# The first two steps of a data-chosen feed-forward layer, laid out ahead of the loops that walk its steps

## The diff under test

The first two steps are written out in a straight line ahead of the nest on SyncE, ScalarE, VectorE and TensorE. Each reads the code of its step (`look_ahead`), and one branch (`enter_step`) goes on into the straight step if the code says "feeds, does not attend", else to the nest. The code of step 1 is read in the midst of step 0 by ScalarE, VectorE and TensorE. The nest follows the straight steps, and its step number is counted on from a register `base`. In the straight steps a wait no longer raises the counter `loop_passed`, as its value is a constant there. TensorE's branch hint in the nest is dropped.

```diff
+        AHEAD = 2
+        def look_ahead(eng, k, active, op, ahead):
+            eng.wait_ge(ctrl_ready, k + 1)
+            eng.reg_load(op, best8_i[0:1, 0:1])
+            best = eng.snap(op, min_val=0, max_val=NOPS - 1)
+            done = eng.snap(active, min_val=4, max_val=4 * NB + 7)
+            at = (best * ROWS + (done >> 2) - 1).with_bounds(min_val=0, max_val=TABLE - 1)
+            eng.reg_load(ahead, next_step[0:1, bass.ds(at, 1)])
+            return best
+        def enter_step(eng, name, k, active, ahead, base):
+            code = eng.snap(ahead, min_val=0, max_val=4 * NB + 3)
+            eng.reg_mov(base, k)
+            eng.br_cmp(code & 3, 2, on_true=f"{name}_step{k}", on_false=f"{name}_others", comp_op="IS_EQ")
+            nc.switch_bb(f"{name}_step{k}")
+            eng.reg_mov(active, ahead)
+            return code
+        def other_steps(eng, name, base, root):
+            eng.reg_mov(base, AHEAD)
+            eng.br(f"{name}_others")
+            nc.switch_bb(f"{name}_others", parent=root)
...
-        def every_step(nest, eng, active, op):
+        def every_step(nest, eng, active, op, base):
+            first = eng.snap(base, min_val=0, max_val=AHEAD)
             i = 0
             for count in LEVELS:
                 i = i * count + nest.enter_context(eng.Fori(0, count))
                 nest.enter_context(eng.If_ne(active, 0))
+            i = i + first
             hold(eng, ctrl_ready, i + 1)
...
             eng.wait_ge(s_, value)
-            eng.sem_inc(loop_passed, 1)
+            if not isinstance(value, int):
+                eng.sem_inc(loop_passed, 1)
...
+            for k in range(AHEAD):                 # SyncE
+                best = look_ahead(sp, k, active, op, ahead)
+                code = enter_step(sp, "sp", k, active, ahead, base)
+                at = place_of(best, code)
+                first_weights(k, at)
+                sp.sem_inc(dma_fa, N_STEP)
+                other_weights(k, at)
+                sp.reg_mov(taken, SUMS * k + (SUMS + SUM_FREE))
+            other_steps(sp, "sp", base, root)
...
-            far = pe.mark_branch_hint_location()
...
+            look_ahead(pe, 0, active, op, ahead)   # TensorE
+            root = nc.cur_bb
+            for k in range(AHEAD):
+                enter_step(pe, "pe", k, active, ahead, base)
+                pe.sem_inc(attn_pe, ATTN_PE)
+                pe.wait_ge(normed, 2 * 4 + 1)
+                feed_first(k)
+                feed_wide(k)
+                if k + 1 < AHEAD:
+                    look_ahead(pe, k + 1, active, op, ahead)
+                feed_out(k)
+            other_steps(pe, "pe", base, root)
             with ExitStack() as nest:
-                i = every_step(nest, pe, active, op)
+                i = every_step(nest, pe, active, op, base)
                 code, attends, feeds = step_flags(pe, active)
-                pe.br_cmp(attends, 0, on_true="pe_keeps", on_false="pe_attends", comp_op="IS_EQ").branch_hint(far)
+                pe.br_cmp(attends, 0, on_true="pe_keeps", on_false="pe_attends", comp_op="IS_EQ")
```

More of the change, by code:

```diff
@@ L643, in step_registers, with first_registers @@
             return active, op
-        def every_step(nest, eng, active, op):
+        AHEAD = 2
+        def first_registers(eng, name):
+            ahead = eng.alloc_register(name + "_ahead")
+            base = eng.alloc_register(name + "_base")
+            return ahead, base
+        def look_ahead(eng, k, active, op, ahead):
[19 more added lines that the diff above has]
+            first = eng.snap(base, min_val=0, max_val=AHEAD)
             i = 0
@@ L756, in _, with place_of, first_weights @@
             active, op = step_registers(sp, "sp")
+            ahead, base = first_registers(sp, "sp")
             taken = sp.alloc_register("sp_taken")
             sp.reg_mov(taken, SUM_FREE)
+            def place_of(best, code):
+                return sp.snap((best + NOPS * NB - (code >> 2) * NOPS).with_bounds(min_val=0, max_val=STEPS - 1))
+            def first_weights(i, at):
+                hold(sp, ffn_pe, FFN_PE * i + 1)
+                dst, src = step_weight(w1_4, "ffn_w1", at)
+                sp.dma_start(dst, src).then_inc(dma_f, 16)
+                sp.dma_start(b1_row, step_row("ffn_b1", at)).then_inc(dma_f, 16)
+                dst, src = step_weight(w2_first, "ffn_w2", at, 1)
+                sp.dma_start(dst, src).then_inc(dma_g, 16)
+                sp.dma_start(b2_row, step_row("ffn_b2", at)).then_inc(dma_g, 16)
@@ new lines, in other_weights @@
+            def other_weights(i, at):
+                with nc.allow_non_contiguous_dma("small biases"):
+                    hold(sp, ffn_act, FFN_ACT * i + 1)
+                    hold(sp, ffn_dve, FFN_DVE * i + DVE_FREE)
+                    sp.dma_start(b1_4, step_vector("ffn_b1", at, 1)).then_inc(dma_b1, 16)
+                    hold(sp, ffn_pe, FFN_PE * i + PE_FREE)
+                    dst, src = step_weight(w2_4, "ffn_w2", at, 1)
+                    sp.dma_start(dst, src).then_inc(dma_w2b, 16)
+                    hold(sp, ffn_act, FFN_ACT * i + ACT_FREE)
+                    hold(sp, summed, SUMS * i + SUM_FREE)
+                    sp.dma_start(b2_4, step_vector("ffn_b2", at, G)).then_inc(dma_b2, 16)
@@ L759, in _ @@
+            root = nc.cur_bb
[8 more added lines that the diff above has]
+            other_steps(sp, "sp", base, root)
             with ExitStack() as nest:
-                i = every_step(nest, sp, active, op)
+                i = every_step(nest, sp, active, op, base)
@@ L761, in _ @@
                 code, attends, feeds = step_flags(sp, active)
                 best = sp.snap(op, min_val=0, max_val=NOPS - 1)
-                at = sp.snap((best + NOPS * NB - (code >> 2) * NOPS).with_bounds(min_val=0, max_val=STEPS - 1))
+                at = place_of(best, code)
                 with sp.If(feeds > 0):
[L765 to L771, removed]
+                    first_weights(i, at)
@@ L780, in _ @@
                         sp.sem_inc(dma_fa, N_STEP)
[L781 to L799, removed]
+                with sp.If(feeds > 0):
+                    other_weights(i, at)
+                with sp.Else():
+                    hold(sp, ffn_act, FFN_ACT * i + 1)
+                    hold(sp, ffn_dve, FFN_DVE * i + DVE_FREE)
+                    sp.sem_inc(dma_b1, 16)
+                    hold(sp, ffn_pe, FFN_PE * i + PE_FREE)
+                    sp.sem_inc(dma_w2b, 16)
+                    hold(sp, ffn_act, FFN_ACT * i + ACT_FREE)
+                    hold(sp, summed, SUMS * i + SUM_FREE)
+                    sp.sem_inc(dma_b2, 16)
                 sp.reg_mov(taken, SUMS * i + (SUMS + SUM_FREE))
             sp.wait_ge(filled, FILLED["sum"])
-            sums = sp.snap(taken, min_val=SUM_FREE, max_val=SUMS * ALL_LEVELS + SUM_FREE)
+            sums = sp.snap(taken, min_val=SUM_FREE, max_val=SUMS * (ALL_LEVELS + AHEAD) + SUM_FREE)
             for h in range(2):
@@ L1315, in _, with feed_first, feed_wide, feed_out @@
             active, op = step_registers(act, "act")
+            ahead, base = first_registers(act, "act")
+            def feed_first(i):
+                hold(act, first_pe, 2 * i + 1)
+                nc.scalar.activation(hid_first, first_hid, ACT.Relu).then_inc(first_act, 1)
+                hold(act, dma_b1, 16 * i + 16)
+            def feed_wide(i, h):
+                hold(act, ffn_pe, FFN_PE * i + PE_FREE + h + 1)
+                nc.scalar.activation(wide_out(h, 0), wide_in(h, 0), ACT.Relu, bias=b1_4).then_inc(ffn_act, 1)
+            def feed_out(i):
+                hold(act, dma_b2, 16 * i + 16)
+                act.wait_ge(filled, FILLED["sum"])
+                for h in range(2):
+                    hold(act, ffn_pe, FFN_PE * i + PE_FREE + 3 + h)
+                    if h == 1:
+                        hold(act, summed, SUMS * i + SUM_FREE + 2)
+                    nc.scalar.activation(h4[:, half(h)], bank(4 * h), ACT.Identity, bias=b2_4).then_inc(ffn_act, 1)
+            look_ahead(act, 0, active, op, ahead)
+            root = nc.cur_bb
+            for k in range(AHEAD):
+                enter_step(act, "act", k, active, ahead, base)
+                act.sem_inc(attn_act, ATTN_ACT)
+                feed_first(k)
+                feed_wide(k, 0)
+                if k + 1 < AHEAD:
+                    look_ahead(act, k + 1, active, op, ahead)
+                feed_wide(k, 1)
+                feed_out(k)
+            other_steps(act, "act", base, root)
             with ExitStack() as nest:
-                i = every_step(nest, act, active, op)
+                i = every_step(nest, act, active, op, base)
                 code, attends, feeds = step_flags(act, active)
@@ L1338, in _ @@
                 with act.If(feeds > 0):
[L1339 to L1351, removed]
+                    feed_first(i)
+                    feed_wide(i, 0)
+                    feed_wide(i, 1)
+                    feed_out(i)
```

(107 more changed lines are left out.)

## What the kernel has to compute

```python
def step(h, p):
    op = jnp.argmax(h[0, 0, :NOPS])
    ...                                   # y: attention with the weights of op
    h = jnp.where(p['am'][op], y, h)
    z = jax.nn.relu(h @ p['w1'][op] + p['b1'][op]) @ p['w2'][op] + p['b2'][op]
    h = jnp.where(p['fm'][op], z, h)
    return (h, None)
out, _ = jax.lax.scan(step, x, xs)        # xs: weights and masks, 33 rows
```

## Where the time went without the edit

| | us |
|---|---|
| median of 3 runs | 584.97 (583.07 to 586.34) |
| span of the profiled execution | 583.1 |
| TensorE busy | 408.5 |
| VectorE busy | 466.4 |
| last variance matmul ahead of the layer (L2085) begins | 542.16 |
| first step: column matmul (L2582) begins | 548.13 |
| second step: column matmul (L2582) begins | 566.05 |
| last ScalarE instruction of the second step (L1351) begins | 576.86 |

### Its profile

The page is one execution under the profiler, slowest core; times in us unless marked ns, Lnnn a source line. Parts: engine busy times, 40 slices in busy tenths (PEclk is TensorE's granted clock), DMA queues, the critical chain, the costliest instruction groups (busy, mean ns, idle before and its releaser), DMA issues.

```text
span 583.1 us, 8815 instructions
## 1 busy us (share of the span) xinstructions
PE 408.5 (70%) x3268; PEld 202.2 (35%) x3276; DVE 466.4 (80%) x582; ACT 197.1 (34%) x226; POOL 342.7 (59%) x304
## 2 busy tenths in 40 slices
PE   6785854748767776776777788999663897556534
PEld 2462312313222222222222334567542444443211
DVE  1999999699999999999999833899977455996213
ACT  2656894313333333333333134330102106212212
POOL 5766201749998998999799724187787630051100
PEclk8978986679999999999999999975557898557765
DMA  8650023646565565555554000000000000000001
GB/s 274 212 147 7 5 82 84 148 105 151 152 172 142 158 166 153 142 168 155 156 156 118 0 3 12 1 2 2 2 2 2 5 19 1 1 2 2 10 11 37
DMA packets 29837, 46.19 MB, mean 79 GB/s; under 512 B 18456, under 2 KB 19900, under 8 KB 28764
## 3 DMA queue, kind: packets, MB, share of 16 engines
q1 hardware_dynamic: 27356, 45.15, 28.5%
q0 software_dynamic: 2368, 0.37, 0.5%
q10 hardware_dynamic: 64, 0.00, 0.0%
HBM read 43.60 MB, written 1.11 MB: 77 GB/s over the span
## 4 chain that ended last, share of the span: by engine, by line
DVE 27%; PE 22%; issue 15%; POOL 10%; ACT 2%; DMA 0%; DVEq 0%; SPq 0%; PEld 0%; POOLq 0%; PEldq 0%; ACTq 0%
DVE hC L1605 10%; PE ps L2207 5%; PE ps L2085 3%; DVE hst L1584 3%; POOL dBu L945 3%; PE ps L2413 2%; POOL work L1026 2%; POOL work L1031 2%; PE ps L2590 2%; DVE work L1584 2%; POOL work L1015 1%; DVE work L1874 1%; PE ps L2293 1%; PE ps L2610 1%; PE ps L2325 1%
## 5 line engine op out<-in xcount | busy, mean ns | idle before, releaser
L1220 ACT ACTIVATE ps<-work,a_neg 128x1020 f32<-128x1020 f32 x64 | 71.2, 1115 | 151.8 <-DVE hst L1584 99.1
L2223 PE MATMUL ps<-hC,ident 128*128 128x512 f32 x256 | 122.2, 600 | 0.0
L1584 DVE TENSOR_TENSOR_SCAN hst<-ps,dBu 128x1024 f32<-128x1024 f32 x43 | 98.2, 2283 | 2.6 <-POOL dBu L945 2.5
L2207 PE MATMUL ps<-late,pick_state 96*128 96x512 bf16 x128 | 40.3, 398 | 65.3 <-DVE hC L1605 64.0
L929 POOL DMA_INDIRECT hit<-in_L_attn_edge_values,tab_i x64 | 64.6, 1010 | 31.3 <-DMA hit<-in_L_attn_edge_values,tab_i 19.1
L945 POOL TENSOR_TENSOR dBu<-work,dA 128x1024 f32<-128x1024 f32 x32 | 75.4, 2357 | 10.4 <-DMA dA<-b_rows_all 4.0
L2223 PEld LDWEIGHTS ps<-hC,ident 128*128 128x128 f32 x256 | 49.4, 193 | 43.2 <-issue 34.9
L945 POOL TENSOR_TENSOR dBu<-work,b_sb 128x1024 f32<-128x1024 f32 x16 | 39.6, 2476 | 39.5 <-DVE dA L1513 37.2
L1605 DVE TENSOR_TENSOR hC<-hst,ps 128x1024 f32<-128x1024 f32 x43 | 51.4, 1196 | 1.8 <-PE ps L2207 1.8
L1584 DVE TENSOR_TENSOR_SCAN work<-ps,dBu 128x1024 f32<-128x1024 f32 x21 | 48.0, 2283 | 1.4 <-POOL dBu L945 1.3
L2207 PEld LDWEIGHTS ps<-late,pick_state 96*128 96x128 bf16 x128 | 7.9, 99 | 116.8 <-DVE hC L1605 113.6
(11 more groups left out here) (382 smaller groups left out, 808.3 us busy)
## 6 DMA issues: line engine op xcount, KB each, us to landing
dA<-b_rows_all SPq DMA_DIRECT2D x64, 256.0 KB, 4.1
b_sb<-b_rows_all SPq DMA_DIRECT2D x32, 256.0 KB, 4.0
work<-b_rows_all SPq DMA_DIRECT2D x32, 256.0 KB, 4.0
work<-in_L_attn_edge_index SPq DMA_DIRECT2D x6, 1024.0 KB, 6.5
dA<-in_L_attn_edge_index SPq DMA_DIRECT2D x1, 1024.0 KB, 5.3
dBu<-in_L_attn_edge_index SPq DMA_DIRECT2D x1, 1024.0 KB, 8.7
hit<-in_L_attn_edge_values,tab_i POOLq DMA_INDIRECT x64, 3.1
late<-work SPq DMA_DIRECT2D x12, 64.0 KB, 2.0
```

Source lines behind the costliest of these rows:

```text
L1220: nc.scalar.activation(dst[:, :, 1:], src[:, :, 1:], ACT.Exp, scale=a_neg[:, n:n + 1]).then_inc(dA_sb, 1)
L1584: V.tensor_tensor_scan(h_buf[i % 3], dA_ps[k], dBu[:, k, :], 0.0, ALU.mult, ALU.add).then_inc(scan_done, 1)
L2207: last = T.matmul(bank(2 + h), pick_state[:, n, :, :].rearrange("p v i -> p (v i)"), parts[:, j * NT + h * HALF:j * NT + (h + 1) * HALF], ...
L2223: last = T.matmul(bank(6 + h), ident[:, :], hC[:, i % 2, h * HALF:(h + 1) * HALF], start=False, stop=(n == S - 1))
```

## A guess before measuring

TensorE's sequencer was taken to set the end where the change acts. The terms -7.8 - 1.8 + 0.5 + 0.3 sum to -8.8 us, so 576.2 us, range 573.0 to 580.0.

## Timing with the edit

Run time went down by 1.5%.

The kernel takes 576.37 us after the change (median of 4 runs, 574.57 to 576.76), against 585.19 us before it (median of 4, 583.07 to 586.34): a ratio of 0.9848, with a 95% interval of 0.9824 to 0.9871. The profiled execution after the change took 576.08 us as a run, and its span is 574.4 us. The spans differ by 8.7 us, the medians by 8.8 us. One run of the kernel before (601.15 us) and one of the experiment with matmuls of zeros (597.22 us) ran in a slower state: all ratios leave them out, and without its slow run that experiment's median is 585.32 us in place of 585.68.

What follows compares the result with a forecast made beforehand.

Steps and rivals of the forecast that it cites:

- Main cause: Between the two steps: without TensorE's walk, the second step begins on the landing of bias b1, 7.8 us less.
- The way into the first step: Ahead of the first step: TensorE's smaller walk after the bias has landed goes away, about 1.8 us less.
- The reads inside the predecessor: Amid step 0: reading the code of step 1 there may hold up the narrowing matmuls, 0.5 us more.
- The tail: Kernel end: TensorE's walk out starts at the outermost loop, one more iteration, one jump back less: 0.3 us more.
- a rival: Straight-step branch costs TensorE the old walk: 6.67 us stay, walk out adds some 2.2, 587.2 us; slower: chance 0.04.

## Looking back

### Why the prediction came out as it did

The change took the kernel from 585.19 to 576.37 us; 576.2 us (573.0 to 580.0) had been forecast. The main cause was the one forecast: TensorE no longer walks back through its loops between the two steps, which is worth 7.94 us. That the time was met so closely is luck: one term was mis-sized by +3.4 us and one of -4.65 us was left out, smaller misses came to -1.0 us, and the work ahead of the layer happened to end 2.36 us later in the profiled execution.

**Main cause: right.** The prediction said that TensorE's sequencer, walking back through the loop and past the attending body, held the second step back, and that without the walk the step would begin on the landing of its bias, 7.8 us sooner. The stretch from the start of the narrowing matmuls (those by w2, the last of a step) to the second step shrank by 7.94 us, from 11.81 to 3.87 us, and the first matmul of that step now begins 0.14 us after the landing. With TensorE alone put back into the loops, the stretch was 11.20 us and the time 584.70 us, that of the kernel before; with TensorE alone straight it was 3.90 us.

How much of the walk is the attending body was not in the prediction. In the kernel before, with nothing changed but TensorE's attending body emptied (code that is passed over with these inputs), the stretch is 5.61 us and the time 576.38 us. So 6.2 us of the walk go with this long body. The blocks of instructions fetched in the stretch go with it too: four in the kernel before and with TensorE alone put back into the loops, none with the body emptied or TensorE straight. That the walk waits for these fetches is likely, but not shown. What makes up the remaining 1.7 us between 5.61 and 3.87 us was not tried apart. The Trainium skill (Advanced Engine Details and Errata, section Control Flow Timing) gives about 51 ns for a branch and 108 ns for a compare with a branch. No run here times one branch alone; the walk measured here is far longer than a few such instructions.

**The way into the first step: right, slightly small.** From the last variance matmul ahead of the layer to the first matmul of the first step, 1.8 us less was forecast and 2.20 us less was measured (5.97 to 3.77 us), again down to the landing of the bias.

**The reads inside the predecessor: a cost that did not come.** For reading the code of the second step in the midst of the first, 0.5 us was set against the gain. The narrowing matmuls started no later, and reading the code behind the first step instead made the time 577.24 us with the same short stretch between the steps (3.73 us). It is the straight code that saves the time, while the place of the read matters little: 0.86 us, on ScalarE's side of the second step.

**The tail: the step that was mis-sized.** For the end of the kernel, the prediction counted 0.3 us more for TensorE's walk out of the loops, begun from the top, with one more iteration to skip and one jump back saved. From the start of the last ScalarE instruction to the end, the tail grew by 3.73 us, from 6.24 to 9.97. Most of the growth is TensorE's: with TensorE alone straight the tail was 10.52 us, and the final barrier waited 8.0 us for TensorE; with TensorE alone back in the loops it was 7.15 us. With every loop cut to a single iteration the tail was 5.51 us and the kernel took 568.88 us, so some 4.5 us of the 9.97 go with iterations that do nothing. That the walk still sets the end was right; its size was guessed from counting jumps, not from a row. A row was at hand: the 2.21 us of "issue" ahead of the first step, where TensorE entered its loops from the top, was used for a rival alone. How much of the growth is the way into the nest and how much the one more iteration was not tried apart.

**The matmuls of the steps: a term left out.** The prediction moved the steps and kept their length. The first step got 1.08 us shorter up to its narrowing matmuls and the second 3.57 us up to its last ScalarE instruction, mostly because TensorE's granted clock was 1.00 (2.4 GHz) and not 0.50 (1.2 GHz) over the second step; its 24 matmuls up to the narrowing ones took 3.50 us in place of 6.04. Not all of it is the clock: with TensorE alone back in the loops, at 0.50, the second step was 0.85 us shorter than before. Before the change the clock fell near 560 us, in the idle gap of 8.79 us, and was still low when the second step began; after it, the clock rose near 556 us, while the narrowing matmuls ran, and stayed up. This gain is not sure: with only TensorE straight, the array idled just 0.26 us between the steps, and the clock still stood at 0.50 from 547 to 563 us. With the attending body emptied, the clock was 1.00 when the second step began and fell near 560 us, 1.2 us after its start; that step took 9.56 us. Filling the old gap in part with matmuls of zeros did not raise the clock in the second step either. What decides the level there stays open.

Against the forecast of -8.8 us the layer gained 11.06: beyond the forecast, -4.65 from the matmuls of the steps, +3.4 in the tail, -0.5 for the cost that did not come, and -0.5 in the way into the first step and the stretch between the steps. The work ahead of the layer ended 2.36 us later in the profiled execution, so that the spans differ by just 8.7 us. Whether this last number is more than the spread of executions was not measured with enough profiles to say.

### What to carry to other kernels

In a loop whose body is chosen by data, the code that an engine jumps over can cost as well: here 6.2 us of TensorE's walk from one step to the next. Look for a long "issue" on one engine with instruction transfers in the same stretch, and for a rarely taken, unrolled body between the loop's head and the usual path. Either straighten the usual path, which gave 8.8 us here, or get the rare body out of its way: emptying it gave 7.7 us, moving it was not tried. Then look at the end: iterations that do nothing are still walked, and the barrier waits for the sequencer that is done last. Cutting the loops to single iterations took another 4.5 us off the tail; leaving them early was not tried.

### What the runs showed of the hardware

The presence of a long unexecuted body cost TensorE 6.2 us from one step to the next (11.81 us with it, 5.61 us with it emptied), with four instruction blocks of 16 KB fetched meanwhile in the first case and none in the second. In the tail after the change, two instruction packets each came on queues q8 and q14 between 563.3 and 574.4 us, and none before the change from 576 us on; with the loops cut to single iterations there were as many (560.8 to 567.6 us), though the tail was 4.5 us shorter. The sequencer's walk ran on beside 3.63 us of queued matmuls: the stretch between the steps was 10.80 us with them and 11.81 us without. TensorE's granted clock over the same second step was 1.00 in three kernels with all engines straight and 0.50 in the kernel before and in the kernels with TensorE back in the nest or TensorE alone straight, with steps of 7.24 to 8.10 us and 9.96 to 11.14 us.
